# Attention block: values and output product of a head group one step later, transposes behind the projections

### What is the reference?

```python
xn = layernorm(x)
qkv = einsum('bse,ehd->bshd', xn, qkv_w) + qkv_b          # 16 heads, q, k, v of 64 each
logits = where(causal, einsum('bqhd,bkhd->bhqk', q, k) / 8, very_negative)
attn = einsum('bhqk,bkhd->bqhd', softmax(logits), v)
attn_out = einsum('bqhd,hde->bqe', attn, out_w) + out_b
x_prev = shift_by_one_token(xn)
r = sigmoid((mu_r * xn + (1 - mu_r) * x_prev) @ W_r)
k = (mu_k * xn + (1 - mu_k) * x_prev) @ W_k
x = x + attn_out + r * (square(relu(k)) @ W_v)
```

### What was edited?

Products with the values are taken one step later (group s-2 in step s), and so is the output product (group s-3). TensorE's order in a step becomes: scores, side jobs 0 and 1, output product, side jobs 2 and 3, all four transposes, values. The transposed probabilities get a second buffer, and so do the sums of the exponentials. Query-key and value projections change places between steps 1 and 2. On VectorE all four mask passes stand together and the reciprocal of the earlier group's head 3 comes behind them; the copies of the transposes come after late_work, which also takes the final addition of the output. On ScalarE the copy of head 1 comes behind side job 2.

```diff
-        (("qk", 4), ("qk", 5), ("v", 1, 0), ("v", 1, 1)),
-        (("qk", 6), ("qk", 7), ("xT",), ("mix_rk",)),
+        (("qk", 4), ("qk", 5), ("qk", 6), ("qk", 7)),
+        (("v", 1, 0), ("v", 1, 1), ("xT",), ("mix_rk",)),
...
-        total = sb("total", [P, GROUP, QB])
+        total = sb("total", [P, 2, GROUP, QB])
-        probsT = sb("probsT", [P, GROUP, CAUSAL])
+        probsT = sb("probsT", [P, 2, GROUP, CAUSAL])
...
                     if s.batch():
                         wait(pe, masked_done, s.heads(k))
+                    else:
+                        wait(pe, copied(k), s.back(2).copies(k))
...
             def out_work(s):
-                u = s.back(2)
+                u = s.back(3)
...
             def pv_work(s):
-                u = s.back(1)
+                u = s.back(2)
...
                 side_work(s, 0)
                 side_work(s, 1)
-                turn_head(s, 0)
-                turn_head(s, 1)
+                out_work(s)
                 side_work(s, 2)
-                turn_head(s, 2)
-                turn_head(s, 3)
                 side_work(s, 3)
...
-                out_work(s)
+                for k in range(GROUP):
+                    turn_head(s, k)
                 pv_work(s)
...
             def step_work(s):          # ScalarE
-                u = s.back(2)
+                u = s.back(3)
...
                 exp_head(s, 2)
+                side_work(s, 2)
                 copy_head(s, 1)
-                side_work(s, 2)
                 exp_head(s, 3)
...
             def step_work(s):          # VectorE
                 u = s.back(1)
-                top_head(s, 0)
+                for k in range(GROUP):
+                    top_head(s, k)
                 invert_head(u, 3)
-                top_head(s, 1)
-                top_head(s, 2)
-                top_head(s, 3)
+                invert_head(s, 0)
+                norm_head(s, 0)
                 mix_work(s)
-                invert_head(s, 0)
+                invert_head(s, 1)
+                late_work(s)
                 copy_head(s, 0)
-                norm_head(s, 0)
-                invert_head(s, 1)
                 copy_head(s, 2)
                 copy_head(s, 3)
                 invert_head(s, 2)
-                late_work(s)
                 norm_head(s, 2)
```

More of the change, by code:

```diff
@@ L428, in pv_work @@
                                 mm = pe.matmul(ps_attn[at, queries], v[:, b, h * D:(h + 1) * D],
-                                               probsT[:, 2 * j + n, cols], start=(b == 0), stop=(b == QB - 1))
+                                               probsT[:, u.t % 2, 2 * j + n, cols], start=(b == 0), stop=(b == QB - 1))
                     mm.then_inc(pv_done, 1)
@@ L502, in exp_head @@
                                               bias=neg_top[:, k, b:b + 1], scale=-1.0,
-                                              accum_out=total[:, k, b:b + 1])
+                                              accum_out=total[:, s.t % 2, k, b:b + 1])
                     last.then_inc(exp_done, 1)
@@ L509, in copy_head @@
                     wait(act, turned, u.heads(k))
-                    wait(act, pv_done, u.back(1).groups())
-                    act.copy(probsT[:, k, :], ps_head[k][:, 0:CAUSAL]).then_inc(probsT_act, 1)
+                    wait(act, pv_done, u.back(2).groups())
+                    act.copy(probsT[:, u.t % 2, k, :], ps_head[k][:, 0:CAUSAL]).then_inc(probsT_act, 1)
             def step_work(s):
-                u = s.back(2)
+                u = s.back(3)
                 if u.batch():
@@ L561, in invert_head @@
                         wait(dve, norm_pool, s.back(1).norms(k))
-                    dve.reciprocal(inv_total[:, k, :], total[:, k, :]).then_inc(inv_done, 1)
+                    dve.reciprocal(inv_total[:, k, :], total[:, s.t % 2, k, :]).then_inc(inv_done, 1)
             def norm_head(s, k):
@@ L576, in copy_head @@
                     wait(dve, turned, u.heads(k))
-                    wait(dve, pv_done, u.back(1).groups())
-                    dve.tensor_copy(probsT[:, k, :], ps_head[k][:, 0:CAUSAL]).then_inc(probsT_dve, 1)
+                    wait(dve, pv_done, u.back(2).groups())
+                    dve.tensor_copy(probsT[:, u.t % 2, k, :], ps_head[k][:, 0:CAUSAL]).then_inc(probsT_dve, 1)
             def mix_work(s):
@@ L603, in mix_work, with late_work @@
                     last.then_inc(mean_done, 1)
+            def late_work(s):
+                if s.t == 2 and s.batch(1):
+                    wait(dve, xnT_hi_done, s.count(1, 2))
+                    dve.tensor_tensor(xnT_lo[:], xnT[:, 1:], xnT_hi[:].bitcast(F32),
+                                      ALU.subtract).then_inc(xnT_split, 1)
                 if s.t == 2 and s.batch(-1):
@@ L609, in mix_work @@
                                              in1=rest[:], op0=ALU.add, op1=ALU.add).then_inc(y_done, 1)
[L611 to L615, removed]
                 if s.t == 3 and s.batch():
```

### Where does the old version spend its time?

The page is one execution under the profiler, slowest core; times in us unless marked ns, Lnnn a source line. Parts: engine busy times, 40 slices in busy tenths (PEclk is TensorE's granted clock), DMA queues, the critical chain, the costliest instruction groups (busy, mean ns, idle before and its releaser), DMA issues.

```text
span 547.5 us, 15739 instructions
## 1 busy us (share of the span) xinstructions
PE 520.2 (95%) x4176; PEld 428.5 (78%) x4176; DVE 381.7 (70%) x2170; ACT 438.7 (80%) x1546; POOL 178.5 (33%) x365
## 2 busy tenths in 40 slices
PE   3899999999999999999999999999999999999997
PEld 2687888878887877878878877878878878877875
DVE  2857767767767767767667767768768667767755
ACT  4878879879788788879879788788879879789774
POOL 3223333323243233334224233233334324233222
PEclk9999999999999999999999999999999999999999
DMA  6000000100000000000000000000000001000000
GB/s 197 2 10 3 10 21 0 29 0 29 0 0 29 0 29 0 1 28 0 29 0 29 0 0 29 0 29 0 0 29 0 29 0 29 0 0 19 2 21 11
DMA packets 11455, 8.78 MB, mean 16 GB/s; under 512 B 1456, under 2 KB 11056, under 8 KB 11440
## 3 DMA queue, kind: packets, MB, share of 16 engines
q1 hardware_dynamic: 10864, 8.59, 5.3%
q10 hardware_dynamic: 576, 0.01, 0.1%
HBM read 6.50 MB, written 2.10 MB: 16 GB/s over the span
## 4 chain that ended last, share of the span: by engine, by line
PE 87%; ACT 5%; issue 5%; DVE 1%; DMA 1%; POOL 0%; SPq 0%; ACTq 0%
PE ps_side L333 27%; PE ps_head L386 17%; PE ps_attn L428 16%; PE ps_head L398 12%; PE ps_out L410 10%; ACT probs L501 2%; ACT qk L478 2%; PE ps_side L369 2%; PE ps_side L373 1%; PE ps_side L370 1%; DMA wqkv<-qkv_w 1%; PE ps_out L448 0%; DVE probs L569 0%; POOL probs L295 0%; DVE scores L552 0%
## 5 line engine op out<-in xcount | busy, mean ns | idle before, releaser
L501 ACT ACTIVATE probs<-scores,neg_top 128x128 f32<-128x128 f32 (+1 forms) x512 | 229.6, 455 | 65.0 <-DVE neg_top L552 64.9
L295 POOL TENSOR_TENSOR probs<-probs,inv_total 128x128 f32<-128x128 f32 (+1 forms) x256 | 125.5, 511 | 329.8 <-DVE inv_total L562 329.8
L552 DVE CUSTOM_DVE_ANT_0 scores<-ps_head,mask 128x128 f32<-128x128 f32 (+1 forms) x512 | 152.9, 352 | 97.1 <-issue 97.1
L478 ACT ACTIVATE qk<-ps_side,bias 128x256 f32<-128x256 f32 x256 | 105.3, 463 | 3.4 <-PE ps_side L333 3.4
L398 PE MATMUL ps_head<-ident,probs 128*128 128x128 f32 x768 | 104.6, 273 | 0.3 <-DVE neg_top L552 0.2
L428 PE MATMUL ps_attn<-probsT,v 128*64 128x256 f32 (+1 forms) x1024 | 97.3, 332 | 7.5 <-issue 7.5
L386 PE MATMUL ps_head<-qk 64*128 64x256 f32 (+1 forms) x1024 | 102.4, 340 | 0.0
L578 DVE COPY probsT<-ps_head 128x384 f32<-128x384 f32 x192 | 99.0, 543 | 4.1 <-PE ps_head L398 3.7
L428 PEld LDWEIGHTS ps_attn<-probsT,v 128*64 128x64 f32 x1024 | 65.6, 136 | 45.8 <-DVE probsT L578 18.7
L501 ACT ACTIVATION_READ_ACCUMULATOR probs<-scores,neg_top 128x1 f32 x512 | 101.0, 197 | 0.0
L386 PEld LDWEIGHTS ps_head<-qk 64*128 64x128 f32 x1024 | 84.1, 189 | 17.2 <-issue 11.2
(11 more groups left out here) (65 smaller groups left out, 646.7 us busy)
## 6 DMA issues: line engine op xcount, KB each, us to landing
x_in<-x SPq DMA_DIRECT2D x16, 128.0 KB, 2.2
x_res<-xT SPq DMA_DIRECT2D x16, 128.0 KB, 2.3
outT<-y SPq DMA_DIRECT2D x16, 128.0 KB, 1.8
wqkv<-qkv_w SPq DMA_DIRECT2D x2, 384.0 KB, 4.7
wqkv<-qkv_w SPq DMA_DIRECT2D x1, 768.0 KB, 6.9
wo<-out_w SPq DMA_DIRECT2D x1, 512.0 KB, 7.3
mix_wr<-w_r SPq DMA_DIRECT2D x1, 64.0 KB, 6.5
mix_wk<-w_k SPq DMA_DIRECT2D x1, 64.0 KB, 6.3
```

The source lines that it names most:

```text
L295: last = pool.tensor_tensor(block_probs, block_probs, inv_total[:, k, b:b + 1].to_broadcast([P, width]), ALU.mult)
L478: last = act.activation(qk[:, p, cols], out[:, cols], ACT.Identity, bias=bias[:, n, p:p + 1])
L501: last = act.activation(probs[:, s.t % 2, k, cols], scores[:, k, cols], ACT.Exp, bias=neg_top[:, k, b:b + 1], scale=-1.0, accum_out=total[ ...
L552: last = dve.tensor_tensor_reduce(scores[:, k, cols], ps_head[k][:, cols], mask[:, cols], -D ** -0.5, HIGHEST, ALU.add, ALU.min, neg_top[: ...
```

### How fast was the old version?

| | before |
|---|---|
| median of 3 runs (lowest to highest) | 550.83 us (548.61 to 550.99) |
| profiled execution: time, span | 549.37 us, 547.5 us |
| TensorE busy (matrix products) | 520.2 us, 95% |
| ScalarE busy | 438.7 us, 80% |
| VectorE busy | 381.7 us, 70% |
| GpSimd busy | 178.5 us, 33% |
| share of TensorE on the chain that ended last | 87% |
| VectorE mask pass (L552), two of them a head | 512 of them, 152.9 us together |
| TensorE's granted clock | full in all 40 slices |

### What did the forecast say?

The prediction took TensorE to bound the kernel, with little slack against ScalarE. Steps of +0.3, +0.3, -0.2 and +0.5 us made about 0.8 us a batch, 12 us in all: 563 us, range 554 to 573 us.

### Faster or slower?

New time over old: 1.0607, so slower.

The changed kernel takes 583.28 us (median; 582.71 to 586.07) against 550.79 us: 1.0607 times the time before, with a 95% interval of 1.0585 to 1.0629. It is slower by 32.5 us.

The account below looks back on a forecast made before the run.

Parts of the forecast that it names:

- The bank sets the start of the fourth job: Steps of groups 0 and 1: transposes replace the output product behind the PSUM bank's release; about 0.3 us longer each.
- The step of group 2 gains 0.2 us by its shorter evictions: Step of group 2: shorter value projections are emptied first, a gain of some 0.2 us.
- The late reciprocal costs step 3 0.5 us: Step of group 3: reciprocal about 1.7 us later, square ends near 274.1, values start at 275.9 instead of 275.40.
- The sum was per batch, times fifteen to sixteen: Whole kernel: +0.3, +0.3, -0.2 and +0.5, about 0.8 us a batch, 12 us in fifteen to sixteen batches.
- The other side: Gaps beside values and projections were the limit; TensorE gains 0.4 us a batch, 544 us; faster by over 0.5%: 0.15.
- The rival that the copies: Follow-up rival, reciprocal back: wait moves to copies, group 3's step falls under 0.3 us, kernel above 576 us; no chance given.

### Why the prediction failed, though its direction and most of its mechanism held

The main cause of the slowdown is two late releases to TensorE, and how much work the new order puts behind them. The eviction of the PSUM bank that the fourth side job reuses comes 5.20 us after the scores, as before, but has transposes, 1.41 us, behind it in place of the output product, 0.96 us: 0.44 and 0.46 us in the steps of groups 0 and 1. And VectorE's reciprocal behind the mask passes of all four heads makes GpSimd's square 1.70 us late, and with it the gate's value product: 0.81 us in the step of group 3. With the reciprocal put back alone the kernel took 560.9 us, with the bank evicted one exponential earlier alone 553.2 us, with both 529.3 us, and with the reciprocal and TensorE's old order both put back 535.1 us, against 583.3 us changed and 550.8 us before.

Point by point, the forecast was 563 us, from 0.8 us a batch, 12 us in all; the measured excess is 1.65 us a batch and some 10 us outside the steady batches. In the traces that is 33.4 us, 21.4 us more than the sum: about 12 us are the steady terms, which were priced too low, 7.2 us the stretch behind the last scores, and 2.0 us the first batch.

- *The bank sets the start of the fourth job, and the transposes behind it lengthen steps 0 and 1 by 0.3 us each.* The mechanism was right: the job starts 5.26 us after the scores in both kernels, and with TensorE's old order the two steps return to 8.46 and 8.31 us. The size was wrong: 0.44 and 0.46 us. The step that failed is the price of what changes places behind the bank, 0.27 us where the runs show 0.45. The output product was charged with its length in the timeline, 1.03 us, though the next work starts 0.96 us after it, and the twelve transposes were charged with twice the time of six, 1.30 us, though in one row they take 1.41 us.
- *The step of group 2 gains 0.2 us by its shorter evictions.* It gained 0.06 us. The mixing products start 0.50 us earlier (4.52 instead of 5.02 us after the scores), and the same 0.45 us of longer work stand behind them, which eats nearly all of it. The prediction shows no working for the 0.2 us; with its own 0.27 us for that work, 0.50 us would have left 0.23.
- *The late reciprocal costs step 3 0.5 us.* Right in cause, 0.81 us in size. The square starts 1.70 us later after the scores than before, as forecast, but takes 0.66 us, not 0.62, and the value product starts 0.14 us behind it (287.10 to 287.24): 5.20 us after the scores, where the prediction's numbers put it at 5.0 to 5.1. It holds TensorE for 0.51 us, not 0.44 (behind no wait, with the reciprocal back, it was 0.43), and the transposes take 1.40 us, not 1.30.
- *The sum was per batch, times fifteen to sixteen.* This is the largest single term that failed: the stretch behind the last scores was not in it. It grew from 15.4 to 22.6 us: the delay adds a round of 3.3 us, and the square, with no projections beside it, holds TensorE for 2.47 us, followed by transposes and values at a lower clock. With the reciprocal back the stretch took 19.2 us. The first batch, 2.0 us longer, was not in the sum either; in it, too, the granted clock fell to 0.50, and twelve transposes took 2.74 us instead of 1.41.
- *The other side: TensorE closes up its gaps and the kernel takes 544 us.* This did not happen, but its premise was sound. With both releases early and the transposes still last, TensorE closed up fully and the kernel took 529.3 us. With the delay nearly alone, in the old order, it took 535.1 us. So neither the delay nor the transposes of four heads in a row cost steady time by themselves. The rival that the copies, now right ahead of the scores that need their bank, hold the step is refuted by the kernel with both releases early: its copies stand in the same late place, and TensorE has no gap in 200 us.

The Trainium skill's page "Perfetto Trace Analysis" (section "Optimization Strategy") advises to find the gaps on the engine that one optimises for, to see which semaphore ends them, and to make that dependency start sooner. The runs agree: moving one reciprocal and one eviction took 53.9 us away.

### What carries over to other kernels?

Here, on an engine that works through a list in order, the length of a step was the time of its last late release plus all that stands behind that release; work is best placed ahead of it, or the release made earlier, before anything else is moved. A small operation (a reciprocal of 0.16 us) can be the head of a chain over three engines, so whoever moves it should follow that chain to the saturated engine. A further pipeline stage is paid for at the drained end, which should have its own term in the sum, since no filler hides its waits.

### What did the runs show of the hardware that was not expected?

Behind the wait of 2.47 us TensorE's granted clock was 0.75 of full for one us and then 0.50, the lower of its levels (1.2 and 2.4 GHz), until it rose again shortly before 568 us; transposes and values took 4.5 us or so there instead of 2.9. With the eviction moved alone, the same wait of 2.47 us in the same place left the clock at 1.00, and the transposes took 1.40 us:

```profile
533.67 0.70 PE L375 MATMUL ps_side<-k_act,mix_wv 128*128 128x256 f32 x2 [2.47 <-POOL k_act L318]
534.21 1.47 PE L402 MATMUL ps_head<-ident,probs 128*128 128x128 f32 x12
...
534.20:537.00 2.80, 2.80 (x29) 2.22 (x27) 2.46 (x8) 1.36 (x5) 0.34 (x1) 1.00 0.00 0
```

So one gap's length did not decide it here. The first batch says the same from the other side: in the changed kernel the clock fell to 0.50 (29 to 32 us) behind two waits of only 1.21 and 0.63 us and 2.5 us of work, and twelve transposes took 2.74 us (28.61 to 31.35). With the eviction moved alone, the clock stayed at 1.00 there and the first batch took 32.7 us instead of 36.0, by the earlier release and the clock together.

```profile
28.61 2.80 PE L402 MATMUL ps_head<-ident,probs 128*128 128x128 f32 x12
...
29.00:30.00 1.00, 1.00 (x7) 1.00 (x6) 0.47 (x1) 0.00 (x0) 0.66 (x2) 0.50 0.02 5
```

The Trainium skill ("TensorE: Matmul & The Clock Gate", "What's actually happening") says that the clock is set by how busy the array has been recently; the trace agrees in that it fell behind idle time both times.

VectorE's two multiplications of one head took 1.10 us (285.53) while GpSimd's two ran (285.51, 0.97 us), against 0.54 to 0.55 us alone; GpSimd's took the same 0.97 us in either case. The Trainium skill ("SBUF — State Buffer", "SBUF: two separate sides") says that the two engines share a port pair as an exclusive lock; the trace agrees in that one of them alone paid; whether it was shut out altogether, these durations do not show. It lay off the path: with the reciprocal back the median of these passes fell from 463 to 342 ns, yet three of the four steps did not move, and the fourth is set by GpSimd's part, which took the same time.
